# Third stage: scores as eight 32x64 products, three of four norms on ScalarE, one maximum; second stage: inner layer computed already turned

**Profile.** How to read it: one execution, slowest core, us unless ns; L and a number is a source line. 1 busy time by engine, 2 the same in 40 slices (tenths; PEclk the granted TensorE clock), 3 DMA queues, 4 the chain that set the end, 5 groups by cost and what they waited for, 6 DMA issues and landing times. The chain is left out here.

```text
span 877.7 us, 24514 instructions
## 1 busy us (share of the span) xinstructions
PE 780.7 (89%) x7789; PEld 531.3 (61%) x7790; DVE 646.2 (74%) x2210; ACT 416.0 (47%) x1072; POOL 362.9 (41%) x388
## 2 busy tenths in 40 slices
PE   6899999999999999862989985799999999999984
PEld 4566666666666666540766663466666666666663
DVE  2768888888888888864333334679999999999883
ACT  3355555555555555420332322555665665665641
POOL 1234444444444444420000003456656656656530
PEclk9999999999999999965999995879999999999975
DMA  5452111111110001002111111001111111111000
GB/s 185 132 210 70 31 32 32 32 30 30 30 30 27 25 26 30 13 19 62 54 45 48 45 43 33 22 23 32 35 44 30 33 42 30 33 42 31 27 21 16
DMA packets 53946, 38.92 MB, mean 44 GB/s; under 512 B 6784, under 2 KB 51840, under 8 KB 53120
## 3 DMA queue, kind: packets, MB, share of 16 engines
q1 hardware_dynamic: 50544, 26.08, 10.1%
q10 hardware_dynamic: 1296, 7.91, 2.6%
q0 software_dynamic: 2048, 4.20, 1.6%
HBM read 26.10 MB, written 12.06 MB: 43 GB/s over the span
## 5 line engine op out<-in xcount | busy, mean ns | idle before, releaser
L557 POOL TENSOR_TENSOR e<-e,row_max 128x1024 f32<-128x1024 f32 x32 | 60.8, 1901 | 176.6 <-DVE row_max L684 176.6
L1239 POOL TENSOR_TENSOR q_heads<-xq_t,head_scaled 128x512 f32<-128x512 f32 x64 | 66.8, 1065 | 86.5 <-ACT xq_t L1197 86.5
L1046 PEld LDWEIGHTS ps_c<-e_c,v_heads_c 64*64 64x64 f32 x2048 | 70.7, 142 | 29.9 <-issue 23.4
L1246 POOL DMA_INDIRECT y_in<-mid_y,idx x32 | 31.3, 979 | 135.2 <-DVE idx L1260 130.2
L1046 PE MATMUL ps_c<-e_c,v_heads_c 64*64 64x64 f32 x2048 | 83.8, 231 | 0.8 <-DVE v_heads_c L1292 0.8
L1068 PE MATMUL ps_c<-q_heads,xk_t 128*128 128x512 f32 x128 | 75.1, 674 | 2.2 <-POOL q_heads L1239 1.6
L503 ACT ACTIVATE g<-ps 128x512 f32<-128x512 f32 x64 | 38.2, 597 | 79.8 <-PE ps L376 79.7
L174 ACT ACTIVATE n_log<-n_var 128x2 f32<-128x2 f32 (+2 forms) x74 | 15.1, 204 | 112.6 <-DVE n_var L197 107.1
L550 POOL TENSOR_TENSOR k_heads<-k_t,weights 128x1024 f32<-128x1024 f32 x32 | 60.9, 1904 | 17.3 <-ACT k_t L508 16.5
L376 PE MATMUL ps<-x_t,wqk 128*128 128x128 f32 x512 | 65.1, 280 | 1.2 <-ACT wqk L487 0.7
L1243 POOL TENSOR_TENSOR e_c<-e_c,row_max_c 128x1024 f32<-128x1024 f32 x32 | 60.7, 1897 | 7.9 <-DVE row_max_c L1274 7.9
(11 more groups left out here) (211 smaller groups left out, 1944.2 us busy)
## 6 DMA issues: line engine op xcount, KB each, us to landing
w<-in_w ACTq DMA_DIRECT2D x2, 2048.0 KB, 8.4
mid_x<-x SPq DMA_DIRECT2D x64, 64.0 KB, 1.6
xs<-mid_sorted SPq DMA_DIRECT2D x40, 64.0 KB, 1.8
mid_y<-y SPq DMA_DIRECT2D x40, 64.0 KB, 1.6
x_t<-in_x_t SPq DMA_DIRECT2D x32, 64.0 KB, 1.8
ctx_t<-in_ctx_p SPq DMA_DIRECT2D x32, 64.0 KB, 2.1
x_nat<-in_x SPq DMA_DIRECT2D x32, 64.0 KB, 2.0
b<-in_b ACTq DMA_DIRECT2D x1, 2048.0 KB, 8.6
```

The costliest lines, as they stand in the source:

```text
L557: pool.tensor_tensor(e[t.m % 2][:, :, :], e[t.m % 2][:, :, :], spread(row_max[t.m % 2][:, :], 2, S), ALU.subtract).then_inc(sub_ready, 1)
L1046: mm = pe.matmul(mix_ps[b][half * S:(half + 1) * S, :], v_heads[rows, half, h * HALF * HD:(h + 1) * HALF * HD], e[t.m][rows, half * HALF + ...
L1239: pool.tensor_tensor(q_heads[:, r, :, :], spread(xq_t[:, r, :], 1, HALF), spread(head_scaled[:, :], 2, S), ALU.mult).then_inc(qexp_ready, 1)
```

**Old kernel.**

| engine | busy us | share | instructions |
|---|---|---|---|
| TensorE, matmul | 780.7 | 89% | 7789 |
| TensorE, weight load | 531.3 | 61% | 7790 |
| VectorE | 646.2 | 74% | 2210 |
| ScalarE | 416.0 | 47% | 1072 |
| GpSimd | 362.9 | 41% | 388 |

**Computes.**

```
# layer 0 FFN: one expert of 8 for each row
probs = softmax(x @ w_gate + b_gate)
h = relu(x @ W1[e] + b1[e])                 # 128 -> 512, of the chosen expert e
x3 = layernorm(x2 + (h @ W2[e] + b2[e]) * max(probs))
# layer 1
x4 = layernorm(x3 + linear_attention(x3))   # decayed scan, turned into one masked product per 64 rows
q = (x4 @ Wq + bq), k = v = (ctx @ Wk + bk) # 16 heads of 8
scores = einsum('bqhd,bkhd->bqhk', q, k) / sqrt(8)
attn = softmax(scores over the queries q)   # axis=-2
x5 = layernorm(x4 + concat(attn @ v) @ Wo + bo)
out = layernorm(x5 + ffn(x5))               # shared squared-relu part; routed part only when it counts
```

**Change tried.** Stage three: the scores of a tile are eight products of 32 rows (four heads) by 64 columns instead of two full ones on a block-diagonal operand, and the spread query tile is half as large; they are copied out of PSUM by one ScalarE operation that stands earlier in ScalarE's order, ahead of the copies of the turned tiles. Keys and queries are projected by one product each and copied by one operation each. ScalarE applies the norm to x3, x4 and x5 (VectorE makes a shift for it and keeps the last norm). The maximum over the scores is one operation instead of two halves. Stage two: GpSimd copies the expert's first weights to a fixed place, four products give the inner layer already turned, the four transposes go, and ScalarE and VectorE each do bias and relu on half.

```diff
+            def hidden(t, half):
+
+                for c in range(2 * half, 2 * half + 2):
+                    mm = pe.matmul(ps[:, 2 + 2 * half + t.m % 2, c % 2 * P:(c % 2 + 1) * P],
+                                   w1[t.m][:, c * P:(c + 1) * P], xs_t[t.m % 2][:, :], start=True, stop=True)
+                return mm
+
             def step(j):
                 if t := j.tile(3):
+                    pe.wait_ge(w1_ready, t.n + 1)
+                    pe.wait_ge(xt_ready, t.n + 1)
+                    wait(pe, first_ready, t.n - 1)
+                    hidden(t, 0).then_inc(first_done, 1)
+                    wait(pe, second_ready, t.n - 1)
+                    hidden(t, 1).then_inc(second_done, 1)
...
-                    pe.wait_ge(h_ready, t.n + 1)
-                    wait(pe, ht_ready, t.n - 1)
-                    for c in range(CH):
-                        mm = pe.transpose(ps[:, 4 + t.m % 2, c * P:(c + 1) * P], h[t.m % 2][:, c * P:(c + 1) * P], w("ident"))
-                    mm.then_inc(ht_done, 1)
...
+        @block.gpsimd
+        def _(pool):
+            pool.wait_ge(tables_ready, 1)
+            pool.wait_ge(keep.ffn_loaded, 80)
+
+            def step(j):
+
+                if t := j.tile(1):
+                    expert = number(pool, expert_i, t, E0 - 1)
+                    wait(pool, second_done, t.n - UNROLL + 1)
+                    pool.wait_ge(tables_ready, 1)
+                    pool.tensor_copy(w1[t.m][:, :],
+                                     keep.w1[:, bass.ds(expert, 1), :].rearrange("p o n -> p (o n)")).then_inc(w1_ready, 1)
...
+                if t := j.tile(3):
+                    expert = number(act, expert_i, t, E0 - 1)
+
+                    act.wait_ge(first_done, t.n + 1)
+                    wait(act, y_done, t.n - 1)
                 if t := j.tile(2):
                     act.wait_ge(xt_done, t.n + 1)
-                    wait(act, h_done, t.n - 1)
+                    wait(act, second_done, t.n - 1)
                     act.activation(xs_t[t.m % 2][:, :], ps[:, t.m % 2, 0:P], ACT.Copy).then_inc(xt_ready, 1)
-                if t := j.tile(4):
-                    act.wait_ge(ht_done, t.n + 1)
-                    wait(act, y_done, t.n - 1)
-                    act.activation(h_t[t.m % 2][:, :, :].rearrange("p c n -> p (c n)"), ps[:, 4 + t.m % 2, :],
-                                   ACT.Relu).then_inc(ht_ready, 1)
-
-            run_turns(act, step, 5, tiles=SLOTS, ahead=4)
+                if t := j.tile(3):
+                    for c in range(2):
+                        last = act.activation(h_t[t.m % 2][:, c, :], ps[:, 2 + t.m % 2, c * P:(c + 1) * P], ACT.Relu,
+                                              bias=keep.b1[:, bass.ds(expert, 1), c])
+                    last.then_inc(first_ready, 1)
+
+            run_turns(act, step, 4, tiles=SLOTS, ahead=5)
 
...
+                    for c in range(2, CH):
+                        last = dve.tensor_scalar(h_t[t.m % 2][:, c, :], ps[:, 4 + t.m % 2, (c - 2) * P:(c - 1) * P],
+                                                 keep.b1[:, bass.ds(expert, 1), c], 0.0, ALU.add, ALU.max)
+                    last.then_inc(second_ready, 1)
...
-        q_heads = new("q_heads", [P, 2, HALF, S])
+        xq_t = new("xq_t", [P, P])
+        q_heads = new("q_heads", [P, GROUP, P])
...
-                for r in range(2):
-                    if t := j.tile(7):
-                        if r == 1 and not j.tile(4):
-                            wait(pe, xkt_ready, before(j, 3))
-                        mix(t, r, range(0 if r else EARLY, HALF)).then_inc(mix_done, 1)
-                    if t := j.tile(4):
-                        pe.wait_ge(qexp_ready, 2 * t.n + r + 1)
-                        if r == 0:
-                            pe.wait_ge(xkt_ready, t.n + 1)
-                            wait(pe, s_read, t.n)
-                        mm = pe.matmul(s_ps[:, r, :], xk_t[:, r, :], q_heads[:, r, :, :].rearrange("p h n -> p (h n)"),
-                                       start=True, stop=True)
-                        if r == 1:
-                            mm.then_inc(s_done, 1)
-
-                wait(pe, turned_ready, turned_before(j))
                 if t := j.tile(7):
-                    pe.wait_ge(mix_ready, 2 * t.n + 2)
-                if not j.tile(4):
-                    wait(pe, xkt_ready, before(j, 3))
-                for k, (lag, ready, src) in enumerate(turned):
-                    if t := j.tile(lag):
-                        pe.wait_ge(ready, t.n + 1)
-                        pe.transpose(turned_ps[k], src[t.m % len(src)][:, :], w("ident")).then_inc(turned_done, 1)
-
-
+                    mix(t, 0, range(EARLY, HALF)).then_inc(mix_done, 1)
+                    mix(t, 1).then_inc(mix_done, 1)
+                if t := j.tile(4):
+                    pe.wait_ge(xkt_ready, t.n + 1)
+                    wait(pe, s_read, t.n)
+                    pe.wait_ge(qexp_ready, t.n + 1)
                 if isinstance(j.n, int):
                     wait(pe, xk_ready, before(j, 5))
                     wait(pe, v_ready, before(j, 2))
                 wait(pe, top_ready, before(j, 8))
                 if t := j.tile(5):
                     mm_rows = pe.matmul(xk_ps, ctx_t[t.m][:, :], w("x1_wk"), start=True, stop=True)
-
+                if t := j.tile(4):
+
+                    for b in range(PER):
+                        for r in range(XH // GROUP):
+                            rows, own = slice(r * ROWS_OF, (r + 1) * ROWS_OF), slice(b * S, (b + 1) * S)
+                            mm = pe.matmul(s_ps[own, r, :], xk_t[rows, own], q_heads[rows, :, own], start=True, stop=True)
+                    mm.then_inc(s_done, 1)
+
+                wait(pe, turned_ready, turned_before(j))
+                if t := j.tile(7):
+                    pe.wait_ge(mix_ready, 2 * t.n + 2)
+                for k, (lag, ready, src) in enumerate(turned):
+                    if t := j.tile(lag):
+                        pe.wait_ge(ready, t.n + 1)
+                        pe.transpose(turned_ps[k], src[t.m % len(src)][:, :], w("ident")).then_inc(turned_done, 1)
...
-                    for r in range(2):
-                        for b in range(PER):
-                            mm_side = pe.matmul(xq_ps[b * S:(b + 1) * S, r, :], w("x1_wq")[:, r * S:(r + 1) * S],
-                                           turned_t[:, P + b * S:P + (b + 1) * S], start=True, stop=True)
+                    mm_side = pe.matmul(xq_ps, w("x1_wq"), turned_t[:, P:2 * P], start=True, stop=True)
...
+            applied = ((2, x3, x3_ready), (3, x4, x4_ready), (8, x5, x5_ready))
...
+                for k, (lag, src, ready) in enumerate(applied):
+                    if t := j.tile(lag):
+                        act.wait_ge(rstd_ready, j.n - 1 if isinstance(j.n, int) else UNROLL * j.q + (j.m - 1))
...
+                        act.activation(src[t.m % len(src)][:, :], norm.sum[k][:, :], ACT.Identity,
+                                       scale=norm.rstd[:, k:k + 1], bias=shift[:, k:k + 1]).then_inc(ready, 1)
+                if t := j.tile(4):
+                    act.wait_ge(s_done, t.n + 1)
+                    wait(act, mix_done, 2 * (t.n - UNROLL + 1))
+                    act.activation(e[t.m][:, :, :].rearrange("p (r h) n -> p r (h n)", r=XH // GROUP), s_ps,
+                                   ACT.Copy).then_inc(s_read, 1)
...
-                if t := j.tile(4):
-                    act.wait_ge(s_done, t.n + 1)
-                    wait(act, mix_done, 2 * (t.n - UNROLL + 1))
-                    act.activation(e[t.m][:, :, :].rearrange("p h n -> p (h n)"), s_ps.rearrange("p r n -> p (r n)"),
-                                   ACT.Copy).then_inc(s_read, 1)
...
-                    for r in range(2):
-                        for b in range(PER):
-                            own = slice(b * S, (b + 1) * S)
-                            last = act.activation(xk_t[own, r, own], xkt_ps[own, r, :], ACT.Identity,
-                                                  bias=w("x1_bk")[own, r:r + 1])
-                    last.then_inc(xkt_ready, 1)
+                    act.activation(xk_t[:, :], xkt_ps, ACT.Identity, bias=w("x1_bk")).then_inc(xkt_ready, 1)
...
-                    for r in range(2):
-                        pool.tensor_tensor(q_heads[:, r, :, :], spread(xq_t[:, r, :], 1, HALF),
-                                           spread(head_scaled[:, :], 2, S), ALU.mult).then_inc(qexp_ready, 1)
+                    pool.tensor_tensor(q_heads[:, :, :], spread(xq_t[:, :], 1, GROUP), spread(head_scaled[:, :], 2, P),
+                                       ALU.mult).then_inc(qexp_ready, 1)
...
-            def largest(t, half):
-
-                own = slice(half * HALF, (half + 1) * HALF)
-                return dve.tensor_reduce(row_max[t.m % 2][:, own], e[t.m][:, own, :], axis=AX.X, op=ALU.max)
+            def largest(t):
+
```

(109 more changed lines are left out.)

74 lines of the change are left out of this document (34 added, 40 removed).

**Outcome.** Change in run time: +10.6%.

The changed kernel took 972.36 us (median of four runs, 970.86 to 974.61) where the kernel before took 880.19 beside it: a ratio of 1.106 [1.1014, 1.1107]. It is 10.6% slower, in the predicted direction, but 40 us above the range.

What follows compares the result with a forecast made beforehand. Stage three was taken as bound by a closed loop with VectorE nearly full, stage two by TensorE. Plus 29 us, minus 20 and plus 3 for collisions gave 893 us, range 850 to 932.

Steps and rivals of the forecast that it cites:

- 1.6 us of score products a turn: Stage three, TensorE: the change takes about 1.6 us of score products a turn off this engine.
- Stage two: TensorE sets the pace; a slot's four transposes go, 0.5 us counted for each of 40 slots, minus 20 us.
- the net: Stage three, loop of a turn: all terms together plus 0.8 us, over some 36 turns plus 29 us.
- the collision: Stage three: a turn's first sum may meet GpSimd's whole subtraction and wait up to 1.9 us; 3 us added to the total.
- the score copy ahead of the turned copies: Stage three, ScalarE: copying the scores before the turned x3 lengthens the loop by 1.02 us a turn.
- the norms of x4 and x5 ahead of x3: Stage three, ScalarE: applying x4 and x5 first adds 0.55 us a turn, an estimate from 379 ns.
- the shift: Stage three, on the loop: the shift adds 0.15 us a turn.
- the undivided maximum: Stage three, between variance and inverse root: adds 0.5 us a turn to the loop.
- the variance step: Stage three: 0.78 us, held by GpSimd's 1.9 us subtraction, which will start about 1 us earlier; minus 0.6 us a turn.
- less waiting around TensorE: Stage three: products moved out of the way on TensorE and less queueing before the sums, minus 0.8 us a turn, estimated.
- its bad case: Stage three: first sums waiting up to 1.9 us for the whole GpSimd subtraction would end near 935 us.

**Why the prediction was wrong in size and right in direction.**

**The main cause was left out: TensorE's clock.** The prediction counted 1.6 us of score products a turn as load taken off TensorE, gave that no cost, and took all of TensorE's durations at the full clock of the trace before. That is the step that failed: the clock was a term put at nothing, without a reason. In the steady part of stage three the granted clock was 1.00 before and is 0.50 in nearly every turn of the changed kernel, and a turn takes 13.38 us instead of 9.30. The loop of a turn runs through TensorE's transposes and projections, which take longer at half clock. The proof is that work came back as time. With seven useless products a turn added behind the scores (and three waits ahead of them), the mean granted clock over the steady stretch rose from 0.52 to 0.97 and the time fell from 969.4 to 894.0 us (both with VectorE's first sum of the turn put ahead of GpSimd's subtraction of the maxima, which otherwise holds it). With that order, ScalarE's score copy behind the copies of the turned tiles and the norms on VectorE, the same seven products brought the mean clock from 0.62 to 1.00 and the time from 922.5 to 871.4 us.

How much of the 4.08 us a turn is the clock's depends on what else is left in. With the first sum ahead of the subtraction a turn at full clock took 10.23 us, 3.15 less than at half clock. With the sum held by the subtraction, as in the change, it took 11.58 us, 1.80 less; twelve idle products stand in that turn, but TensorE still waited 0.40 us for the applied x3 behind them, so they did not set it. As an estimate from these rows, the change without the loss of clock would have taken about 913 us: 856.2 with the stage-two part alone, and 25 steady turns at 2.28 us over the 9.30. That is inside the predicted range, so by this estimate it is the clock that put the time outside it.

The Trainium skill, "TensorE: Matmul & The Clock Gate", section "What's actually happening", says of this clock that "the default state is throttled, and activity releases the throttle." These runs agree: added activity took the granted clock from 0.52 back to 0.97.

**What took the clock away is shown in part.** The change cut the score products from 2.25 us a turn to 0.69, and seven idle products of 1.83 us in all at the full clock, put behind them, undid nearly all of the loss where the first sum stood ahead of the subtraction. Both times that the clock came back in the steady part of the changed kernel, TensorE then waited 3.05 and 3.04 us for the applied x3, and behind the wait the clock was 0.50. But a long wait is not all of it: with the seven idle products, ScalarE's order as in the change and the first sum ahead, the clock still fell once in the steady stretch, to 0.50 for most of a turn, where TensorE had waited no longer than 0.34 and 0.74 us.

The trace before held a sign of it. One turn there, at the start of the stage, from 569.61 to 582.71 us, ran at a granted clock of 0.52 and took 13.10 us, 3.8 more than a steady one; TensorE had waited 1.62 us for an applied norm shortly before. A change that takes work from TensorE had to be asked what the clock would do.

**The sum by parts.** Steps from one run to the next, on one path; another order of the steps would divide it otherwise, and the idle products are themselves work:

| what is in the kernel | us | step |
|---|---|---|
| before | 880.97 | |
| stage-two part alone | 856.23 | -24.7 |
| + new score and projection products in TensorE's new order, one maximum, the wait of the subtraction for the first sum, seven idle products; norms on VectorE, score copy behind the turned copies | 871.35 | +15.1 |
| + three norms on ScalarE, score copy first | 893.99 | +22.6 |
| - the idle products: the clock falls | 969.39 | +75.4 |
| - the wait for the first sum: the change as made | 972.36 | +3.0 |

The last step is no larger than the scatter of single runs (970.86 to 974.61 us for the change). No kernel run here with the stage-three part was as fast as the stage-two part alone.

**Stage two was right.** Predicted 20 us less, for part of the four transposes; with that part alone the kernel took 856.2 us, 24.7 less. That is as much as all of the transposes' time, 0.62 us for each of 40 slots, where 0.5 had been counted.

**For the loop at full clock the net was right and its terms were not.** Predicted was plus 0.8 us a turn; with the clock held by seven idle products, and without the collision, a turn took 10.23 us against 9.30, plus 0.9. But the score copy ahead of the turned copies, the norms of x4 and x5 ahead of x3 and the shift were priced at 1.72 us together, and with the copy moved behind the turned copies and the norms put back on VectorE a turn still took 9.78 us: 0.45 less. The rest (the undivided maximum, the variance step, less waiting around TensorE), priced at minus 0.9, came out as plus 0.48. So the net was met in part by luck. The two kernels do not part the terms cleanly: the copy moved back still stands ahead of the key and query copies, where before it stood behind them, and in the changed kernel itself that move took only 0.42 of its 1.02 us off the turn.

**The collision was named and too lightly weighted.** The prediction added 3 us for a first sum that might meet the whole subtraction on GpSimd, and put 935 us as its bad case. The variance step did come free, 0.17 us for 0.78, as it had expected. The first sum did meet the whole 1.9 us subtraction: 1.31 us a turn at half clock, 2.02 at full clock, against 0.33 when ordered ahead of it. At half clock the order is worth at most 3 us of the total (972.4 to 969.4): a steady turn took 13.38 us either way. With the clock at full it lengthens a turn by 1.35 us (11.58 against 10.23), and the kernel with twelve idle products but the hold left in took 955.0 us: its clock did not hold either (a mean of 0.84). So collision and clock work together.

The Trainium skill, "SBUF — State Buffer", section "Who interferes with whom", says that a VectorE instruction with two SBUF inputs contends with a GpSimd instruction that reads SBUF. The trace agrees: in a run of the change with twelve idle products the first sum began 0.03 us after a subtraction of 1.90 us and took 2.02 us, with its end 0.15 us behind that one's.

**What was thought afterwards and fell.** That ScalarE's order alone costs the clock: with the norms back on VectorE and the score copy behind the turned copies the kernel still took 929.9 us with turns at 0.60 and 0.82. That the held sum alone costs it: with the hold removed from that kernel it took 922.5 us, and turns at 0.50 to 0.88. **What stays open:** idle products do not tell the smaller score products from the merged projections (eight products became two); both take work from TensorE, the scores much more. The change also reordered TensorE's work (the mixing products and a key projection now stand ahead of the scores), and no run has the small scores alone on the kernel before. And what tips the clock in a given turn was not found.

**What to carry to other kernels.**

Before taking work off a busy TensorE, look at the granted clock turn by turn: where a kernel has lost it even once, less work can cost more time than it frees, if the loop that sets the turn runs through that engine. Test it with products that nobody reads, in more than one place; where they make the kernel faster and the granted clock higher, the clock is a cause. Moving real work into that place is the next thing to try, which no run here did. And an operation moved earlier on one engine moves what it triggers: ask which instruction with two operands from SBUF that one will then meet.

**What was not expected of the hardware.**

- A full TensorE row is not followed at once by the full clock. With the norms on VectorE, the score copy later and the first sum ahead of the subtraction, turns with 12.46 of 12.46 us recorded busy ran at 0.50, the turns behind them at about 0.6 and then at 0.73 to 0.88, and then the clock fell again. A turn of the kernel before with 13.10 of 13.10 us busy was followed by one at 1.00. At half clock the same work fills more of the row.
- Products that nobody reads, seven a turn, took 51 and 75 us off kernels of 922.5 and 969.4 us.
- A VectorE sum of 0.33 us took 1.31 to 2.02 us beside a GpSimd operation of 1.90.
- Applying a norm from SBUF to 128x128 values took 0.484 us on ScalarE and 0.379 on VectorE.
